# The bias rows of the second stack awaited by row 1 alone, the weights loaded from ScalarE's queue, the code broadcasts earlier and in finer parts

### Which function is being tuned?

```python
h = tanh(concat(emb1[x // 128], emb2[x % 128]) @ W.T + b)       # (32, 512, 64), float32
q, k, v = (heads(layernorm(h) @ w) for w in (Wq, Wk, Wv))
wei = softmax(where(causal, q @ k.T * scale + slope * (s - t), -inf))
h = h + merge(wei @ v) @ Wo + bo
h = h + layernorm(h) @ weight.T + bias
```

### What was edited?

Row 0 on PE no longer awaits the copy of the bias rows; row 1 does, and so does SyncE before it writes the maximum rows of row 0 into the first stack, from which the copy reads. The ten loads of weights are issued from ScalarE's queue, at its start, and no longer from SyncE's between the first and the later code broadcasts. The code broadcasts come in six parts in place of four, and the parts of turns 5 and 6 each wait for one earlier turn. Turns 5 and 6 are embedded at step 13 in place of 12 of the second fill iteration, so behind VectorE's last low part of q and k (step 12.5).

```diff
@@ -35,11 +35,11 @@
 TURNS = BATCH // TURN
 
 
-EMBED_AT = {2: (1, 3), 5: (3, 5), 12: (5, 7), 14: (7, TURNS)}
+EMBED_AT = {2: (1, 3), 5: (3, 5), 13: (5, 7), 14: (7, TURNS)}
 
 
 NORM_PARTS = [(0, 1), (1, BATCH)]
-CODE_PARTS = [(1, 3), (3, 5), (5, 7), (7, TURNS)]
+CODE_PARTS = [(1, 2), (2, 3), (3, 5), (5, 6), (6, 7), (7, TURNS)]
 
 
 
@@ -150,7 +150,8 @@
         halves = [stack[1][:, side, :, :].rearrange("p h s -> p (h s)").bitcast(BF16)
                   .rearrange("p (e n) -> p e n", e=2) for side in range(2)]
 
-        code_part = [halves[0], halves[1], halves[0],
+        code_part = [halves[0][:, :, 0:TURN * SEQ], halves[0][:, :, TURN * SEQ:2 * TURN * SEQ], halves[1],
+                     halves[0][:, :, 0:TURN * SEQ], halves[0][:, :, TURN * SEQ:2 * TURN * SEQ],
                      probs[:, 1, 0, 0:TURN, :].rearrange("p k n -> p (k n)").bitcast(BF16)
                      .rearrange("p (e n) -> p e n", e=2)]
         bn1 = probs[:, 1, 1, 2:4, :].rearrange("p k n -> p (k n)")[:, 0:BATCH * T * 6].rearrange("p (t s) -> p t s", s=6)
@@ -335,20 +336,10 @@
             for i in range(TURN):
                 sp.dma_start(code_bc[i], codes_dram[:, i * SEQ:(i + 1) * SEQ].partition_broadcast(P)
                              ).then_inc(code_loaded[i], 16)
-            with nc.allow_non_contiguous_dma("weights and broadcasts, once"):
-                for half in (0, C):
-                    for n, w in enumerate((wq, wk, wv)):
-                        sp.dma_start(stage[half:half + C, n * H * D:(n + 1) * H * D], w).then_inc(loaded, 16)
-                sp.dma_start(ffnw_in[0:C, :], ffn_w).then_inc(loaded, 16)
-                sp.dma_start(wo_sb[:], wo.rearrange("(g p) c -> p g c", p=P)).then_inc(loaded, 16)
-                sp.dma_start(ffn_b_col[C:P, :], ffn_b.unsqueeze(1)).then_inc(loaded, 16)
-                sp.dma_start(bo_bc[:], bo.partition_broadcast(P)).then_inc(loaded, 16)
             for part, (first, last) in enumerate(CODE_PARTS):
 
-                if part == 2:
-                    sp.wait_ge(onehot_done, TURN * CODE_PARTS[0][1])
-                if part == 3:
-                    sp.wait_ge(onehot_done, TURN)
+                if first >= 5:
+                    sp.wait_ge(onehot_done, TURN * (first - 3 if first < 7 else 1))
                 sp.dma_start(code_part[part][:, :, 0:(last - first) * TURN * SEQ],
                              codes_dram[:, first * TURN * SEQ:last * TURN * SEQ].partition_broadcast(P)
                              ).then_inc(part_loaded[part], 16)
@@ -356,6 +347,8 @@
             def load_max_rows(row, d, g):
                 if row.has(d):
                     n = row.b + d
+                    if n == 0 and g == 0:
+                        sp.wait_ge(bias_copied, 16)
                     sp.wait_ge(nm_row, 2 * n + g + 1)
                     for part, rows in enumerate((nm_high, nm_low)):
                         sp.dma_start(stack[row.par(d)][ALIBI_ROWS + part:ALIBI_ROWS + part + 1, 0, g * HG:(g + 1) * HG,
@@ -480,6 +473,15 @@
                 act.wait_ge(emb_ready, b + 1)
                 dst = h_all[:, b, :, :].rearrange("p t c -> p (t c)")
                 act.activation(dst, m_bank[i % 2][:, 0:T * C], ACT.Tanh).then_inc(h_done, 1)
+
+            with nc.allow_non_contiguous_dma("weights and broadcasts, once"):
+                for half in (0, C):
+                    for n, w in enumerate((wq, wk, wv)):
+                        act.dma_start(stage[half:half + C, n * H * D:(n + 1) * H * D], w).then_inc(loaded, 16)
+                act.dma_start(ffnw_in[0:C, :], ffn_w).then_inc(loaded, 16)
+                act.dma_start(wo_sb[:], wo.rearrange("(g p) c -> p g c", p=P)).then_inc(loaded, 16)
+                act.dma_start(ffn_b_col[C:P, :], ffn_b.unsqueeze(1)).then_inc(loaded, 16)
+                act.dma_start(bo_bc[:], bo.partition_broadcast(P)).then_inc(loaded, 16)
 
             act.preload_act_table_set("exp_and_others")
             act.wait_ge(const, CONST_STEPS)
@@ -667,7 +669,7 @@
                     codes = code_bc[i]
                     dve.wait_ge(code_loaded[i], 16)
                 else:
-                    part = [first <= EMBED_AT[r][0] < last for first, last in CODE_PARTS].index(True)
+                    part = [first <= turn < last for first, last in CODE_PARTS].index(True)
                     at = (b - TURN * CODE_PARTS[part][0]) * SEQ
                     codes = code_part[part][:, :, at:at + SEQ]
                     dve.wait_ge(part_loaded[part], 16)
@@ -876,6 +878,8 @@
                 st, dst = stack[row.par(0)], m_bank[r % 2]
                 if idx == 0:
                     pe.wait_ge(stacked[g], 16 * STACK_DMAS * (row.b + 1))
+                if row.b == 1 and r == 0:
+                    pe.wait_ge(bias_copied, 16)
                 await_count(pe, m_used, STEPS * row.b + r - 1)
                 for hh, extent, col in bank_blocks(k):
                     head, diag = g * HG + 2 * half + hh, (extent - 1) * P
@@ -1021,7 +1025,6 @@
             iteration(FILL[1])
             pe.wait_ge(h_done, BATCH)
             pe.wait_ge(const, BIAS_STEPS)
-            pe.wait_ge(bias_copied, 16)
             over_rows(iteration)
 
 
```

### What did one profiled run look like?

The page is one execution under the profiler, slowest core; times in us unless marked ns, Lnnn a source line. Parts: engine busy times, 40 slices in busy tenths (PEclk is TensorE's granted clock), DMA queues, the critical chain, the costliest instruction groups (busy, mean ns, idle before and its releaser), DMA issues.

```text
span 903.4 us, 22644 instructions
## 1 busy us (share of the span) xinstructions
PE 847.4 (94%) x7495; PEld 618.3 (68%) x7495; DVE 695.1 (77%) x2860; ACT 679.8 (75%) x1480; POOL 693.8 (77%) x839
## 2 busy tenths in 40 slices
PE   3757999999999999999999999999999999999994
PEld 2644767777777777777777777677777777777653
DVE  4766788877878878878878788878878887878762
ACT  3341788888888888888888888888888888888773
POOL 7100698888888888888888888888888888888850
PEclk9885999999999999999999999999999999999997
DMA  4753666555665556665566655565555665556300
GB/s 160 274 123 71 142 142 141 128 123 131 149 143 118 136 128 140 140 137 128 128 137 149 138 122 128 129 147 130 136 128 129 149 146 128 127 128 138 78 7 12
DMA packets 86715, 116.69 MB, mean 129 GB/s; under 512 B 32772, under 2 KB 36420, under 8 KB 85828
## 3 DMA queue, kind: packets, MB, share of 16 engines
q1 hardware_dynamic: 86600, 115.26, 54.5%
HBM read 9.09 MB, written 4.26 MB: 15 GB/s over the span
## 4 chain that ended last, share of the span: by engine, by line
PE 86%; DVE 5%; DMA 4%; SPq 2%; ACT 2%; issue 1%; DVEq 0%; ACTq 0%
PE m_bank L882 21%; PE s_bank L900 17%; PE o_bank L917 17%; PE b_bank L982 7%; PE l_bank L930 6%; PE b_bank L962 3%; PE a_bank L1001 3%; PE a_bank L951 3%; PE a_bank L952 2%; DMA stack<-nm_low 2%; DVE unused L699 2%; PE m_bank L863 2%; PE a_bank L940 2%; PE a_bank L992 1%; DMA stack<-codes_scratch 1%
## 5 line engine op out<-in xcount | busy, mean ns | idle before, releaser
L699 DVE CUSTOM_DVE_ANT_0 unused<-m_bank,causal 128x512 bf16<-128x512 f32 (+3 forms) x1024 | 456.1, 485 | 142.2 <-PE m_bank L882 134.7
L498 ACT ACTIVATE probs<-s_bank 128x512 f32<-128x512 f32 x640 | 367.4, 602 | 94.3 <-PE s_bank L900 92.0
L882 PE MATMUL m_bank<-stack 98*128 98x512 f32 (+3 forms) x1024 | 298.5, 354 | 15.1 <-DMA stack<-stack 11.8
L426 POOL TENSOR_SCALAR_AFFINE_SELECT probs<-probs 128x640 f32<-128x640 f32 (+2 forms) x384 | 173.0, 482 | 155.6 <-ACT probs L498 155.6
L900 PE MATMUL s_bank<-stack 100*128 100x512 f32 (+3 forms) x1024 | 270.8, 326 | 3.8 <-ACT probs L498 1.8
L882 PEld LDWEIGHTS m_bank<-stack 98*128 98x128 f32 x1024 | 173.3, 193 | 117.6 <-issue 87.8
L310 POOL TENSOR_TENSOR tail<-probs 128x768 f32<-128x768 f32 x124 | 227.5, 1835 | 10.3
L900 PEld LDWEIGHTS s_bank<-stack 100*128 100x128 f32 x1024 | 185.5, 191 | 22.9 <-ACT probs L498 5.0
L917 PE MATMUL o_bank<-probs,values 128*32 128x512 f32 (+3 forms) x2048 | 177.3, 442 | 1.9 <-DVE mixed L738 1.9
L313 POOL TENSOR_TENSOR tail<-tail,probs 128x512 f32<-128x512 f32 x124 | 159.1, 1283 | 9.7
L316 POOL TENSOR_TENSOR tail<-tail,probs 128x256 f32<-128x256 f32 x124 | 91.1, 735 | 9.7
(11 more groups left out here) (110 smaller groups left out, 1011.2 us busy)
## 6 DMA issues: line engine op xcount, KB each, us to landing
stack<-nat SPq DMA_DIRECT2D x768, 128.0 KB, 2.3
stack<-codes_scratch SPq DMA_DIRECT2D x3, 2048.0 KB, 8.8
out_dram<-out_sb SPq DMA_DIRECT2D x32, 128.0 KB, 2.3
probs<-codes_scratch SPq DMA_DIRECT2D x4, 256.0 KB, 5.7
probs<-codes_scratch SPq DMA_DIRECT2D x1, 1024.0 KB, 11.5
stack<-nm_high SPq DMA_DIRECT2D x64, 8.0 KB, 1.8
stack<-nm_low SPq DMA_DIRECT2D x64, 8.0 KB, 1.8
probs<-in_L_attn_Wq_dram SPq DMA_DIRECT2D x2, 64.0 KB, 4.6
```

The source lines that it names most:

```text
L426: ins = pool.affine_select(out=part, in_=part, compare_op=ALU.is_ge, fill=0.0, base=0, pattern=[[0, width], [1, P]], channel_multiplier=-1)
L498: act.activation(probs[:, g, half, k, :], s_bank[idx % 2][:], ACT.Exp).then_inc(exp_done, 1)
L699: ins = dve.tensor_tensor_reduce(out=unused[:, r % 2, col:col + extent * P], in0=src[:, col:col + extent * P], in1=causal[:, SEQ - extent ...
L882: ins = pe.matmul(dst[:, col:col + extent * P], st[0:ALIBI_ROWS, 0, head, diag:diag + P], st[0:ALIBI_ROWS, 1, head, 0:extent * P], start=T ...
```

### What were the times without the change?

| what | before |
|---|---|
| time, median of 3 runs | 908.29 us (908.01 to 908.91) |
| the profiled execution: time, span | 905.22 us, 903.4 us |
| mean granted clock of TensorE | 0.968 |
| PE busy | 847.4 us (94% of the span) |
| VectorE busy | 695.1 us (77%) |
| GpSimd busy | 693.8 us (77%) |
| ScalarE busy | 679.8 us (75%) |
| chain that ended last | PE 86%, DVE 5%, DMA 4%, SyncE's queue 2%, ACT 2% |

### What was expected?

PE was taken to bound the kernel once attention rows run, so only the fill before them could yield time. Sum: 908.3 - 7.0 (copy wait) - 0.3 (small terms) = 901.0 us, range 896.8 to 903.6.

### Faster or slower?

Run time went down by 0.69%.

| what | before | after |
|---|---|---|
| time, median of 20 runs each, compared on the same chips | 909.89 us (906.95 to 913.14) | 903.76 us (899.04 to 906.86) |
| ratio, with its 95% interval | | 0.9931 (0.9916 to 0.9946) |
| profiled execution: time, span | 905.22 us, 903.4 us | 905.7 us, 904.0 us |
| mean granted clock of TensorE | 0.968 | 0.964 |
| chain that ended last | PE 86%, DMA 4%, SyncE's queue 2% | PE 89%, DMA 3%, SyncE's queue 0% |

The kernel is 0.69% faster. Why the first trace was so short is taken up in the last experiment.

What follows compares the result with a forecast made beforehand.

Steps and rivals of the forecast that it cites:

- The main cause: Fill before row 0: PE idles 11.76 us, last for the bias rows' copy; the change takes this wait off its path.
- Only the part of the idle time beyond the layer norm is won: Head of row 0: transposes of the next row's x still need ScalarE's four activations, ending at 65.57; about 7.0 us won.
- its base: Time of the whole kernel before, 908.3 us, from which the forecast subtracted its gains.
- its small terms: Fill: 0.3 us and perhaps 1 us gained by earlier broadcasts and weights, some 1 us lost; 0.3 us subtracted.
- The slower way that the forecast named: Fill: code parts crowd out the stacks and the late low part stalls turns by 9 us, ending at 910.5; slower 0.03.
- Earlier weights and code broadcasts bring 0.3 us, perhaps 1 us more: Fill, second part's first turn: one-hot code starts some 0.3 us earlier; perhaps 1 us later on from less crowded transfers.
- Turns 5 and 6 at step 13 in place of 12 lose about 1 us: Fill: VectorE does the last low part of q and k before these turns, awaiting ScalarE's cast; some 1 us lost.
- The low clock in row 0 stays: Row 0: granted clock 0.50 stays, only earlier, as PE still idles about 5 us; full speed would save up to 4 us.

Runs made afterwards that it cites:

- the last experiment: The kernel before, unchanged, profiled a second time; its profiled execution took 911.2 us, against 905.22 us in the first trace.

### Why was the prediction right in the cause and wrong in the time?

The forecast was faster, 901.0 us (896.8 to 903.6); measured were 903.76 us against 909.89 us, ratio 0.9931 (0.9916 to 0.9946). The direction and the cause held; the time came out 0.16 us above the range.

**The main cause.** PE no longer stands idle for the copy of the bias rows ahead of row 0. With the wait for the copy moved to row 1 and nothing else changed, the kernel before went from 910.52 us to 904.17 us, ratio 0.9913 (0.9889 to 0.9936), as much as with the whole change. PE's idle time for the copy was 11.76 us in one trace of the kernel before and 12.17 us in a second.

**Only the part of the idle time beyond the layer norm is won: right.** The forecast took 7.0 us of the 11.76 us, since the transposes of the next row's x stand behind the first scores in PE's queue and need ScalarE's four activations. In the trace after, PE starts row 0's scores right behind the last tanh and then idles 4.64 us for exactly these activations; the transposes start 0.14 us behind them. In the second trace of before, the activations end at 68.34 + 1.65 = 69.99 us and the transposes start at 77.27 us, 7.3 us later, so some 7.1 us could be won there. (The forecast's 7.0 us is measured from a piece of the chain that begins at 72.64 us; the transposes themselves start at 72.44 us, which makes it 6.9 us.)

**The step that failed: two terms of the sum, its base and its small terms.** The sum was 908.3 - 7.0 - 0.3 = 901.0 us. Its base, 908.3 us, was the median of the three runs known then; twenty runs gave 909.89 us, 1.6 us more. What it subtracted, 7.3 us, measured 6.1 us (909.89 - 903.76), 1.2 us less. Either error alone would have left the time inside the range; the two together put it 0.16 us outside. The base is the larger and the surer one: as a ratio the forecast, 901.0/908.3 = 0.992, lies inside the measured interval, so the 1.2 us aren't clear of the noise. The traces show where they can come from. The forecast set a gain of 0.3 us and perhaps 1 us from earlier broadcasts against a loss of some 1 us from the later step, and kept 0.3 us of gain; no trace shows the gain, and the loss measures some 1.6 us (both below).

The single trace that the forecast was read from was also unusual. It placed the transposes near 65.6 us; after the change they came at 71.35 us, because the whole fill ended 5.6 us later than in that trace. That trace was of an execution of 905.22 us, below all timed runs of before (lowest 906.95 us); a second one, of 911.2 us, has the transposes at 77.27 us where the first has 72.44 us. The range was drawn too narrow for a base known from three runs. The slower way that the forecast named, a stall of 9 us more, doesn't add up to its 910.5 us (901.0 + 9 is 910.0); nothing hangs on that.

**Earlier weights and code broadcasts bring 0.3 us, perhaps 1 us more: not seen.** The first one-hot code of turn 1 (the second group of four batch rows) stands at 27.18 us after the change, against 24.85 and 26.05 us in the two traces of before; with only the wait for the copy moved, and the old order of loads, it stands at 27.18 us too. In two more traces with early loads and broadcasts it is at 25.50 and 26.42 us. The loads did move, and SyncE issued the first of the later code parts at 9.10 us and no longer at 15.97 us; a second queue shows in the list of queues of the page after (packets, MB, share of 16 engines).

```profile
q1 hardware_dynamic: 86088, 114.75, 54.4%
q8 instruction: 60, 0.98, 0.5%
q10 hardware_dynamic: 1056, 0.51, 0.2%
```

But the first code of turn 1 still waits for the layer norm of row 0 and the set-up of the weights on VectorE, which the change leaves in place. The Trainium skill, page "DMA: Bandwidth & Descriptors", section "Issuing engines are not separate DMA queues", says that DMAs from another engine's queue run on the same 16 DMA engines and save only the issuing time. The traces agree as far as they go: SyncE got free 6.9 us earlier, and VectorE had no earlier start from it.

**Turns 5 and 6 at step 13 in place of 12 lose about 1 us: right in kind, too small, and half of what the step does was missed.** After the change VectorE waits 1.93 us for ScalarE's cast ahead of turn 5, as forecast. With turns 5 and 6 put back to step 12 the time was 902.71 us, 1 us below the change's median (the intervals overlap). In the traces the stretch from the last code of turn 4 to the last tanh, less one pause of PE that varies between executions, is 15.9 to 16.6 us in four with step 12 and 17.6 to 18.4 us in four with step 13, so the loss is some 1.6 us. What the forecast didn't see is that the step also hides the copy. SyncE issues in order, and the twelve issues of the second stack group (transfers of q and k into the first stack) take 8.4 to 9.3 us; in the kernel before they are still going on when the last one-hot code is made (63.14 us in the second trace), and the copy goes out only behind them (69.55 us). At step 13 they are done earlier, the copy goes out at once, and PE's wait falls to 6.2 us. Step 13 alone gave 906.35 us against 909.91 us, ratio 0.9968 (0.9949 to 0.9987); the whole change without the moved wait gave 0.9949 (0.9929 to 0.9969). So the two measures overlap, since each shortens the same wait. By the ratios, the moved wait alone gave 0.87% and the step alone 0.32%, in sum 1.2%; the whole change, which has both, gave 0.69% (0.54% to 0.84%), no more than the moved wait alone. With the bias wait off the path, the copy's time no longer counts there, and the step has only its cost left.

**The low clock in row 0 stays: right.** The granted clock is 0.50 (1.2 GHz) from 72 to 90 us both before and after, although the idle time ahead of it was less than half. It also ends earlier, as forecast: from 90 to 100 us the granted clock is 0.93 after, and 0.77 and 0.64 in the two traces of before.

### What carries over to other kernels?

When a wait ends on a DMA, look at when the DMA was issued and what stands ahead of it in its queue, not only at how long it takes: here half of an 11.8 us wait was twelve other issues in the same in-order queue. Ask then what else the waiting engine needs next, since only the part of the wait beyond that is won, and two remedies for one wait don't add up. Where single executions stray by as much as the effect, take the size from ratios and a second trace of the kernel before, and the mechanism from the traces.

### What was not expected of the hardware?

The fill of one and the same kernel varied by 5 us between two executions, and the rest of its 900 us by little more than 1 us. One piece of that is a pause of PE in the embedding of turn 4, always ahead of the same 28 products, for which the profile shows no releaser ("issue"): 1.38 and 3.65 us in the two traces of before, 2.29 us after, 1.47 to 3.39 us in the others. The DMA engines are full then. Queues of the second trace of before from 44 to 49 us (packets, MB, share of 16 engines):

```profile
q1 hardware_dynamic: 735, 1.30, 103.7%
q8 instruction: 1, 0.02, 1.6%
```

One packet of the instruction queue falls into the same stretch, so PE may have waited for its next instructions behind the stack and code transfers. The Trainium skill, page "Runtime: NRT & Kernel Launch", section "Instruction fetch mechanics", says that each engine's sequencer fetches its instructions in 16 KiB blocks through a DMA queue of its own and that crossing a block is mostly hidden. The packet's 0.02 MB agrees with the block. The eight traces say more: in each of them such a packet falls 2.4 to 2.9 us ahead of the moment at which PE goes on (45.6 and 48.35 us in the second trace of before, 42.2 and 44.64 us in the first), while the pause itself is 1.38 to 3.65 us long. So the end of the pause keeps step with the packet, and its length hangs on when the packet comes. That PE waits for the instructions in the packet fits this but isn't shown, since no run changed the fetch.
